# Three 32-column pieces for the W_out product of the tail stage

**Trace summary.** How to read it: one execution, slowest core, us unless ns; L and a number is a source line. 1 busy time by engine, 2 the same in 40 slices (tenths; PEclk the granted TensorE clock), 3 DMA queues, 4 the chain that set the end, 5 groups by cost and what they waited for, 6 DMA issues and landing times. The chain is left out here.

```text
span 5855.5 us, 90817 instructions
## 1 busy us (share of the span) xinstructions
PE 3261.4 (56%) x38384; PEld 2726.9 (47%) x38384; DVE 3372.5 (58%) x4122; ACT 1768.1 (30%) x3401; POOL 2894.8 (49%) x2617
## 2 busy tenths in 40 slices
PE   4872246658734366658744366667843365366333
PEld 3861144548632365547632255557732254344222
DVE  5257732464678754474678754474678834545333
ACT  2124324421233244431234233431233223133000
POOL 1000000464566654364556654475566655667776
PEclk9955555568766665568756665568866666565555
DMA  3941283459733575359833484369943464744333
GB/s 55 187 59 23 40 164 94 117 119 205 158 90 97 125 178 148 103 125 208 169 91 96 118 187 137 102 145 202 182 113 84 113 179 115 188 148 132 113 105 92
DMA packets 773559, 747.60 MB, mean 128 GB/s; under 512 B 575121, under 2 KB 652337, under 8 KB 768721
## 3 DMA queue, kind: packets, MB, share of 16 engines
q1 hardware_dynamic: 648737, 401.89, 33.1%
q0 software_dynamic: 124416, 339.90, 20.6%
HBM read 621.76 MB, written 121.38 MB: 127 GB/s over the span
## 5 line engine op out<-in xcount | busy, mean ns | idle before, releaser
L2099 POOL DMA_INDIRECT e_gb<-corner_table,e_idx x2592 | 2879.6, 1111 | 2939.8 <-DMA e_cws<-cw_all 1197.6
L2160 DVE TENSOR_TENSOR e_vw<-e_gb,e_pc 128x1024 f32<-128x1024 f32 x576 | 777.0, 1378 | 673.5 <-DMA e_gb<-corner_table,e_idx 638.5
L2126 PE MATMUL e_pv<-shifts,e_vw 128*128 128x128 f32 x2304 | 485.1, 380 | 456.4 <-DVE e_vw L2164 456.0
L2126 PEld LDWEIGHTS e_pv<-shifts,e_vw 128*128 128x128 f32 x2304 | 386.9, 197 | 490.6 <-DVE e_vw L2164 469.4
L497 PE MATMUL e_pw<-wk,e_vt 128*64 128x64 f32 (+1 forms) x2880 | 330.1, 288 | 358.3 <-DVE e_xr L2175 228.1
L497 PEld LDWEIGHTS e_pw<-wk,e_vt 128*64 128x64 f32 (+1 forms) x2880 | 284.4, 195 | 432.5 <-issue 268.1
L2164 DVE TENSOR_TENSOR e_vw<-e_vw 128x1152 f32<-128x1152 f32 x288 | 407.2, 1414 | 9.9
L511 PE MATMUL b_p<-b_x,b_tt 100*100 100x96 f32 x4096 | 389.6, 256 | 13.9 <-DMA b_tt<-zl 13.8
L2136 ACT ACTIVATE e_vt<-e_pv 128x512 f32<-128x512 f32 x288 | 184.4, 640 | 693.6 <-PE e_pw L2126 692.8
L511 PEld LDWEIGHTS b_p<-b_x,b_tt 100*100 100x100 f32 x4096 | 383.4, 174 | 17.4 <-DMA b_tt<-zl 16.4
L1908 ACT ACTIVATE f_xall<-f_p 64x384 f32<-64x384 f32 (+2 forms) x320 | 301.8, 1057 | 196.4 <-PE f_p L1804 194.3
(11 more groups left out here) (322 smaller groups left out, 7663.4 us busy)
## 6 DMA issues: line engine op xcount, KB each, us to landing
b_tt<-zl SPq DMA_DIRECT2D x256, 234.0 KB, 8.9
b_tt<-zl SPq DMA_DIRECT2D x128, 390.0 KB, 10.0
e_gb<-corner_table,e_idx POOLq DMA_INDIRECT x2592
d_px<-x_halo SPq DMA_DIRECT2D x32, 1152.0 KB
corner_table<-f_xn SPq DMA_DIRECT2D x128, 288.0 KB
f_xall<-xpad SPq DMA_DIRECT2D x10, 2400.0 KB, 16.1
x_halo<-d_xo SPq DMA_DIRECT2D x128, 144.0 KB
d_wd<-wd_rows SPq DMA_DIRECT2D x8, 1890.0 KB, 31.1
```

The source lines that it names most:

```text
L2099: nc.gpsimd.indirect_dma_start(self.gb[k][:, 4 * q:4 * q + 4, :].rearrange("p a c -> p (a c)"), None, T.table[m], off)\
L2126: last = nc.tensor.matmul(dst, vw[:, a, 2 * q:2 * q + nq, :].rearrange("p k c -> p (k c)"), T.ident[:, :], start=(a == 0), stop=(a == 1), ...
L2160: v.tensor_tensor(dst, self.gb[k][:, 4 * k0:4 * k1, :].rearrange("p (k a) c -> p k a c", a=4), bc(w, [128, k1 - k0, 4, C], 3), ALU.mult).t ...
```

**Old kernel.**

| what | value |
|---|---|
| time, median of 3 runs | 5881.02 us (5861.56 to 12246.51) |
| profiled execution | 5857.23 us, span 5855.5 us |
| TensorE matmul, weight load | 56%, 47% of the span |
| VectorE, ScalarE, GpSimd | 58%, 30%, 49% of the span |
| stage F of the first group, 920 to 1075 us | 155 us; TensorE 107.66, ScalarE 75.41, VectorE 48.18, GpSimd 0.00 us busy; granted clock 0.52 |
| after the last stage F, 5410 to 5856 us | 446 us; GpSimd 326.12, VectorE 158.18, TensorE 137.71 us busy |

**Computes.**

```python
# third layer, after its 8 steps of a gated scan in log space
h_final = jnp.exp(log_h[-1])
return h_final @ W_out + b_out          # added to x
...
# fourth layer: a deformable convolution of _gn(x)
offsets = conv3x3(x, offset_w) + offset_b
val = (four bilinear corners of x at py, px)
out = jnp.einsum('bhwkc,kcf->bhwf', val, kernel.reshape(KK, C, F))
x = x + _L0(_gn(x)); x = x + _L1(_gn(x)); x = x + _L2(_gn(x)); x = x + _L3(_gn(x))
```

**Change tried.** The 96 stationary columns of each `W_out` product are taken in three pieces of 32 columns, written to the PSUM partitions 0 to 31, 32 to 63 and 64 to 95, where they were taken in one piece of 64 and one of 32. The contraction (66 rows), the 64 moving columns, the order of the products and all waits stay. `split_mm_32` is already in the kernel: stage D uses it for its convolution (120 rows, 3 x 32 stationary columns, 48 moving ones).

```diff
             for i in range(8):
-                last = split_mm(nc, self.pm[:, i, :], hv[:, 8 * g + i, :], T.wo[:, :])
+                last = split_mm_32(nc, self.pm[:, i, :], hv[:, 8 * g + i, :], T.wo[:, :])
             last.then_inc(S.f_m_full, 1)
```

**Outcome.** The edit saved 3.3% of the run time.

The changed kernel takes 5671.11 us (median of 4 runs, 5661.61 to 5689.09) against 5872.41 us before: ratio 0.9667, 95% interval 0.9628 to 0.9706. The 5872.41 us count in one run of the kernel before that took 12246.51 us; the ratio leaves it out, and without it the median before is 5863.79 us, 193 us above the changed kernel. Run once more beside the kernel before on another occasion it took 5681.05 us, ratio 0.9688 (0.9671 to 0.9705). The profiled executions span 5855.5 us before and 5659.9 us after, 195.6 us less.

A forecast was written before the change was run, and what follows sets the result against it. The prediction took stage F's W_out products, for which VectorE waits 312.6 us, as the bound. Three four-image parts gaining 135 us and the last two parts 30 made 165 us, from about 5865 to 5700 us, range 5655 to 5765.

The forecast's parts named there:

- unequal pieces run one after the other and equal ones overlap: Stage F's W_out products: pieces of 64 and 32 columns take 0.81 us in turn; stage D's equal pieces overlap, 0.22 us.
- Reading the price from another stage: Stage D's 0.22 us per product carried to stage F: 0.22 to 0.29 us, a turn falling from 6.6 to about 2.3 us.
- The limit behind it: Stage F, from a part's second image on: ScalarE's copies precede the norm's square; gain about 9 us, later images 10 to 13.
- The term that was too small: Stage F, last group's two parts: 22 us each at most, gathers near their limit, 30 us counted for both.
- The three parts of four images: Stage F's four-image parts: some 45 us gained in each, 135 us for three.
- The way to the other side: Stage F: strided weight loads let pieces overlap only partly, 0.5 us per product, gain about 95 us, 5775 us; within 2% 0.10.

**Why the prediction was right.**

The prediction was that the kernel would become faster by about 165 us, to 5700 us (5655 to 5765). It took 5671.11 us, ratio 0.9667, and the profiled executions differ by 195.6 us.

- **Main cause.** At the granted clock of 0.50 a `W_out` product of 96 stationary columns in pieces of 64 and 32 took 0.81 us; in three pieces of 32 it takes 0.24 us. Two things cost the time: TensorE paid for every change between a 64-wide and a 32-wide piece, and the two could not overlap. An image needs three turns of eight such products. With the same two pieces reordered so that a turn had 8 or 1 changes of width in place of 15, VectorE's wait for a turn fell from 6.62 to 5.45 and 4.23 us, 0.171 us per change. With three pieces of 32 issued so that neighbours fell into the same columns of the array it was 4.62 us, and side by side 2.05 us. So 2.6 of the 4.57 us gained per turn are changes of width, and the remaining 2.0 us are put down to the overlap. The Trainium skill, "TensorEngine Tiling (Array Packing)", Key Properties, says that changing the tiling mode drains TensorE and that different tiles load and compute in parallel. The trace agrees with both, if 64 and 32 columns are two such modes: 0.171 us per change of width, and 4.62 against 2.05 us for neighbours in the same and in different columns.
- **It isn't the width of 32 itself.** With the second piece widened from 32 to 33 columns the kernel took 5686.86 us where it had taken 5864.14 us. Widened to 64 it took 5685.08 us, beside 5866.62 us.
- **What the prediction had and had not of this.** It said that unequal pieces run one after the other and equal ones overlap. It didn't name the price of a change of width, over half of the gain per turn; that was in its sum because it read whole products from the trace, 0.81 us for the unequal kind and 0.22 us for the equal kind. Equal width was also not quite the condition: 64 with 33 overlaps.
- **Reading the price from another stage was sound.** The 0.22 us came from stage D's convolution, which does 96 columns in three pieces of 32; from it the prediction estimated 0.22 to 0.29 us and 2.3 us per turn. Measured: 0.24 us and 2.05 us. With stage D put back to 64 and 32 columns its product took 0.69 us and the kernel 5986.59 us.
- **The limit behind it was named rightly, for the images where it was read.** The prediction gave the first image of a part (a group of images that pass the tail stage together) 13 us, the second 9 and later ones 10 to 13, because from the second on ScalarE's four groups of copies stand ahead of the square of the group norm. From VectorE's last correction of `ht`, the products' input, to that square, the first image of the first part now takes 8.7 us (22.4 before), the second 13.2 us (22.9 before), the third 15.2 (27.8) and the fourth 20.3 (29.2): 13.7, 9.7, 12.6 and 8.9 us less. With only one of every eight products left in, the second image's stretch stayed at 13.2 us: it waits for ScalarE's copies, no longer for the products. The fourth image's fell further, to 17.5 us, so there the products are still in part on the path; its transposes also wait 23.00 us behind a tile of the deformable convolution. The prediction had not priced that, and its 10 to 13 us for a fourth image was too much by 1 to 4.
- **The term that was too small.** For the last group's two parts of two images the prediction counted 30 us, 22 each at most, as the gathers on GpSimd were thought near their limit. They gave 26.9 + 21.1 = 48 us. In the first of them GpSimd's wait for VectorE fell from 44.3 to 15.7 us, in the stretch of the second that the prediction read from 25.4 to 4.1 us: the gathers left room for nearly all of it. The prediction read nothing of the first of the two. Its groups by line of GpSimd, before (4795.8 to 4969 us) and then after (4647.9 to 4794.2 us):

```profile
L2099 POOL DMA_INDIRECT e_gb<-corner_table,e_idx x84 | 89.2, 1062 | 87.0 <-DVE e_vw L2160 44.3 <-issue 23.8 <-DMA e_cws<-cw_all 19.0
```

```profile
L2099 POOL DMA_INDIRECT e_gb<-corner_table,e_idx x85 | 90.9, 1069 | 58.5 <-issue 24.1 <-DMA e_cws<-cw_all 18.7 <-DVE e_vw L2160 15.7
```

- **The rest of the sum.** The three parts of four images gave 42.8, 50.6 and 44.6 us, 138 against 135 us forecast. With 48 against 30 us for the last two and 9.6 us outside the tail stages, for which nothing was counted, this is 195.6 against 165 us. In two executions of the changed kernel one stretch outside the tail stages differed by 15.6 us (1032.9 and 1048.5 us), so no cause is claimed for the 9.6 us.
- **The way to the other side didn't come.** The fear was that loads of stationary columns lying 24 elements apart would let the pieces overlap only in part (0.5 us per product, a gain of 95 us; from 5865 us that is 5770 and not 5775). With 0.24 us per product they do overlap. One piece of all 96 columns, though, took about 0.2 us per record and the kernel 5721.87 us; what makes so wide a piece dear was not shown.

**What to carry to other kernels.**

Where small products are split by stationary columns, don't let pieces of 32 columns alternate with wider ones (33, 36 and 64 went well with 64 here, and 32 with 32), and send neighbours to different columns of the array. A remainder of 32 columns is better widened by one, or everything cut at 32, than sent as it is; the runs with the wider piece read a neighbour's column and so left other values in the result, so a kernel that keeps it needs a spare column, and such a kernel wasn't run. Look at start-to-start times in TensorE's timeline: pieces that overlapped started within a few hundredths of a microsecond, pieces of 64 and 32 some 0.4 us apart at the granted clock of 0.50. Before counting on a gain times its number of places, ask for each place what engine comes next in line; here it was ScalarE's copies for the second images, read from the trace beforehand, and a tile's work besides for the fourth.

**What the runs showed of the hardware that was not expected.**

- A piece of 33 columns behind one of 64 costs far less than a piece of 32 there: with it a turn of eight products waited 2.41 us, with 32 columns 6.62 us.
- Even without overlap, grouping pays: eight pieces of 64 and then eight of 32 waited 4.23 us, 2.39 us less than the same pieces alternating.
- A single piece of 96 columns (3.37 us per turn) is slower than two of 64 (2.40 us) and than three of 32 (2.05 us), though it has the fewest records.
